# A four-layer graph network on eight cores: first row block, test steps and one weight pair rescheduled

### Which function is being tuned?

```python
x = layernorm(x + L0(x, adj, adj))      # (C @ dinv*(A+A.T)/2+I*dinv) @ x, C = adj
x = layernorm(x + L1(x, adj, ...))      # edge attention, masked by adj, softmax, sum over heads, @ x
x = layernorm(x + L2(x, adj, weight))   # 3-bit weights, 4-bit activations, relu, adj @ support
x = layernorm(x + L3(x, adj, W_q, ...)) # masked attention: softmax(scale * q @ k.T * adj) @ v, relu
```

### What does the change do?

1. The diagonal and the scalars are loaded over ScalarE's queue, no longer SyncE's; the first load of SyncE's queue is row block 0 of adj.
2. Blocks of x get semaphores of their own (`x_in0` to `x_in7`); the sum and B wait for adj alone.
3. The sum of block 0 is split: ScalarE sums columns 0 to 1023, VectorE the others, and VectorE adds the two.
4. For block 0 TensorE does the high halves of seven tiles first, then the low ones. `constants()` moves from behind block 2 to VectorE's start.
5. Three test steps (0, 1, 2) lie in the first stage, no longer four; step 3 goes to the second, and each tile there comes one step earlier in the order. Tiles 12 and 13, and 14 and 15, share a pair of slots.
6. In the first stage v2's low halves of tiles 8 and 9 come one tile later, the low half of a tile with a test comes between `symmetric` and `scaled`, `weight_deviation` ahead of the test.
7. The split of W_q moves from steps 14 and 15 of the second product to the third: ScalarE behind the first `turned`, VectorE behind `bias_pair`.

```diff
-CHECKS_FIRST = {10: 0, 11: 1, 13: 2, 14: 3}
-CHECKS_SECOND = [(n,) for n in range(4, 14)] + [(14, 15)]
-WEIGHTS_AT = (12, 12, 14, 14)
+CHECK_UNITS = tuple((n,) for n in range(12)) + ((12, 13), (14, 15))
+CHECKS_FIRST = {10: 0, 11: 1, 13: 2}
+WEIGHTS_AT = 12
...
         def _(sp):
-            sp.dma_start(a_diag, a["diag"]).then_inc(S("diag_in"), 16)
...
-                    sp.dma_start(x[:, n, :], a["x"][n * P:(n + 1) * P, :]).then_inc(arrived, 16)
+                    sp.dma_start(x[:, n, :], a["x"][n * P:(n + 1) * P, :]).then_inc(S(f"x_in{n % 8}"), 16)
...
         def _(act):
+            act.dma_start(a_diag, a["diag"]).then_inc(S("diag_in"), 16)
+            act.dma_start(mem.scal[:], a["scalars"]).then_inc(S("scalars_in"), 16)
...
             def summed(k):
                 act.wait_ge(S(f"rows_in{k % SLOTS}"), landed(k))
+                if k == 0:
+                    act.activation(unread[0][:, 0:HALF], stage[0][:, 0:HALF], ACT.Copy, accum_out=half_sums[:, 0:1])\
+                        .then_inc(S("half_sum"), 1)
+                    return
...
             for n in range(ROUNDS):
                 turned(OWN, n)
+            weight_high(1, 0)
+            weight_high(1, 1)
...
+            def first_sum():
+                dve.wait_ge(S("rows_in0"), landed(0))
+                chained(dve.tensor_reduce(half_sums[:, 1:2], stage[0][:, HALF:N], axis=AX.X, op=ALU.add))
+                dve.wait_ge(S("half_sum"), 1)
+                dve.tensor_tensor(row_sum[:, 0:1], half_sums[:, 0:1], half_sums[:, 1:2], ALU.add)\
+                    .then_inc(S("row_sum"), 1)
...
+            constants()
+            first_sum()
             b_rows(0)
...
             for k in range(1, T):
                 b_rows(k)
                 v1_low(k)
-                if k == 2:
-                    constants()
...
                 first_out(i)
+                if i == HT + 1:
+                    v2_low(HT)
+                if i == HT + 2:
+                    v2_low(HT + 1)
+                    weight_deviation()
                 if i == HT + 4:
                     weight_steps()
-                v2_low(i)
-                if i == HT + 2:
-                    weight_deviation()
                 if i in CHECKS_FIRST:
                     symmetric(CHECKS_FIRST[i])
+                if i >= HT + 2:
+                    v2_low(i)
+                if i in CHECKS_FIRST:
                     scaled(CHECKS_FIRST[i])
...
                     bias_pair()
+                    weight_low(1, 0)
+                    weight_low(1, 1)
...
+            def first_block():
+                pe.wait_ge(S("B_made"), 1)
+                for h in range(2):
+                    pe.wait_ge(S(("v1_high", "v1_low")[h]), 1)
+                    for j in range(RESIDENT):
+                        pe.matmul(psum[:, j, :], B[:, 0, j * P:(j + 1) * P], v1[:, 0, h, :], start=(h == 0), stop=False,
+                                  skip_group_check=True)
```

More of the change, by code:

```diff
@@ L60 @@
 T_BANKS, CI_BANK = (4, 5), 2
-CHECKS_FIRST = {10: 0, 11: 1, 13: 2, 14: 3}
-CHECKS_SECOND = [(n,) for n in range(4, 14)] + [(14, 15)]
-WEIGHTS_AT = (12, 12, 14, 14)
-WEIGHT_PARTS = ((0, 0), (0, 1), (1, 0), (1, 1))
+CHECK_UNITS = tuple((n,) for n in range(12)) + ((12, 13), (14, 15))
+CHECKS_FIRST = {10: 0, 11: 1, 13: 2}
+WEIGHTS_AT = 12
 VERDICT_AT = 4
@@ L270, in structured @@
     rho_sum = col(T)
+    half_sums = miss[:, 0:2]
     quarter, minus_quarter = col(), col()
@@ L283, in landed, with slot_part @@
     def landed(n):
-        return 16 * sum(2 if i < T else 1 for i in range(n % SLOTS, n + 1, SLOTS))
+        return 16 * sum(1 if i < T else len(CHECK_UNITS[(i - T) // 2]) for i in range(n % SLOTS, n + 1, SLOTS))
     CHECK = T
-    LOADS = CHECK + 2 * T
+    LOADS = CHECK + 2 * len(CHECK_UNITS)
+    FIRST_UNITS = len(CHECKS_FIRST)
+    unit_of = {i: u for u, unit in enumerate(CHECK_UNITS) for i in unit}
+    def slot_part(i, plain):
+        u = unit_of[i]
+        at = i * P if i == CHECK_UNITS[u][0] else 0
+        return stage[(CHECK + 2 * u + plain) % SLOTS][:, at:at + N - i * P]
     def turned_slot(i):
-        return stage[(CHECK + 2 * i) % SLOTS][:, i * P:N]
+        return slot_part(i, 0)
     def plain_slot(i):
-        return stage[(CHECK + 2 * i + 1) % SLOTS][:, i * P:N]
+        return slot_part(i, 1)
     def slot_free(n):
@@ L299, in slot_free @@
             return [("row_sum", n + 1), ("B_made", n + 1)]
-        i, plain = divmod(n - CHECK, 2)
-        return [("miss" if plain else "asym", i + 1)]
+        u, plain = divmod(n - CHECK, 2)
+        return [("miss" if plain else "asym", CHECK_UNITS[u][-1] + 1)]
     SECOND, THIRD = HT, HT + T
@@ L357, in _ @@
                     sp.dma_start(stage[n % SLOTS], a["adj"][n * P:(n + 1) * P, :]).then_inc(arrived, 16)
-                    sp.dma_start(x[:, n, :], a["x"][n * P:(n + 1) * P, :]).then_inc(arrived, 16)
+                    sp.dma_start(x[:, n, :], a["x"][n * P:(n + 1) * P, :]).then_inc(S(f"x_in{n % 8}"), 16)
                 else:
[L361 to L367, removed]
+                    u, plain = divmod(n - CHECK, 2)
+                    for i in CHECK_UNITS[u]:
+                        if plain:
+                            sp.dma_start(plain_slot(i), a["adj"][i * P:(i + 1) * P, i * P:N]).then_inc(arrived, 16)
+                        else:
+                            sp.dma_start(turned_slot(i), a["adjT"][i * P:(i + 1) * P, i * P:N]).then_inc(arrived, 16)
                 if n == SLOTS:
@@ L509, in v1_high @@
             def v1_high(k):
+                act.wait_ge(S(f"x_in{k % 8}"), 16 * (k // 8 + 1))
                 act.wait_ge(S("dz"), k + 1)
@@ L576, in _ @@
                     support(m - 2)
-                if 0 < m <= len(CHECKS_SECOND):
-                    for n in CHECKS_SECOND[m - 1]:
-                        squared(n)
+                if m and FIRST_UNITS + m <= len(CHECK_UNITS):
+                    for i in CHECK_UNITS[FIRST_UNITS + m - 1]:
+                        squared(i)
                 if m >= 2:
                     v3_high(m - 2)
-                for part, at in zip(WEIGHT_PARTS, WEIGHTS_AT):
-                    if m == at:
-                        weight_high(*part)
+                if m == WEIGHTS_AT:
+                    weight_high(0, 0)
+                    weight_high(0, 1)
             qT_out(T - 2)
@@ L706, in b_rows @@
                                   accum_out=count[:, k:k + 1]).then_inc(S("B_made"), 1)
+            def first_sum():
[4 more added lines that the diff above has]
+                    .then_inc(S("row_sum"), 1)
             def v1_low(k):
+                dve.wait_ge(S(f"x_in{k % 8}"), 16 * (k // 8 + 1))
                 dve.wait_ge(S("v1_high"), k + 1)
@@ L784, in symmetric @@
             def symmetric(i):
-                for n in (CHECK + 2 * i, CHECK + 2 * i + 1):
+                for n in (CHECK + 2 * unit_of[i], CHECK + 2 * unit_of[i] + 1):
                     dve.wait_ge(S(f"rows_in{n % SLOTS}"), landed(n))
@@ L962, in _ @@
                 summed_up(m)
-                checks = CHECKS_SECOND[m] if m < len(CHECKS_SECOND) else ()
+                checks = CHECK_UNITS[FIRST_UNITS + m] if FIRST_UNITS + m < len(CHECK_UNITS) else ()
                 for n in checks:
@@ L983, in _ @@
                     d_row_out()
-                for part, at in zip(WEIGHT_PARTS, WEIGHTS_AT):
-                    if m == at + 1:
-                        weight_low(*part)
+                if m == WEIGHTS_AT + 1:
+                    weight_low(0, 0)
+                    weight_low(0, 1)
             support(T - 2)
@@ L1241, in filler @@
                     last.then_inc(S("part_psum"), 1)
+            def first_block():
[5 more added lines that the diff above has]
+                                  skip_group_check=True)
             for k in range(T):
+                if k == 0:
+                    first_block()
                 pe.wait_ge(S("v1_low"), k + 1)
-                for j in range(RESIDENT):
+                for j in range(RESIDENT if k else 0):
                     for h in range(2):
```

### What did one profiled run look like?

The page is one execution under the profiler, slowest core; times in us unless marked ns, Lnnn a source line. Parts: engine busy times, 40 slices in busy tenths (PEclk is TensorE's granted clock), DMA queues, the critical chain, the costliest instruction groups (busy, mean ns, idle before and its releaser), DMA issues.

```text
span 388.7 us, 5365 instructions; the slowest of 8 cores (381.2 to 388.7 us)
## 1 busy us (share of the span) xinstructions
PE 356.8 (92%) x2022; PEld 174.0 (45%) x2022; DVE 272.6 (70%) x540; ACT 169.5 (44%) x226; POOL 64.9 (17%) x139
## 2 busy tenths in 40 slices
PE   2689899999999979899999989998998999999894
PEld 1234344444444434344444435553445665555441
DVE  0777574589777667799886666895757573776874
ACT  1665675632143462465653342424234143355440
POOL 5222223300000001111211111112033322101001
PEclk9899999999999999999999999999999999999998
DMA  7999999980035558666444114003645533100001
GB/s 205 317 306 273 334 320 324 335 285 2 0 112 180 175 155 185 169 187 189 131 116 129 55 43 135 29 29 135 187 141 185 195 137 135 29 1 2 0 2 55
DMA packets 16204, 57.53 MB, mean 148 GB/s; under 512 B 2201, under 2 KB 2993, under 8 KB 12978
## 3 DMA queue, kind: packets, MB, share of 16 engines
q1 hardware_dynamic: 12530, 45.12, 38.3%
q0 software_dynamic: 1344, 7.87, 6.0%
q10 hardware_dynamic: 2304, 4.20, 2.8%
HBM read 52.45 MB, written 4.73 MB: 147 GB/s over the span
## 4 chain that ended last, share of the span: by engine, by line
PE 36%; DVE 18%; DMA 10%; ACT 6%; issue 4%; POOL 3%; SPq 0%; DVEq 0%; POOLq 0%; ACTq 0%
PE psum L1266 16%; PE psum L1366 9%; DMA arena<-in_adj 6%; PE psum L1299 3%; DMA arena<-in_adjT,arena 2%; DMA arena<-in_W_qT 2%; DVE arena L795 2%; ACT arena L526 2%; DVE arena L788 2%; ACT arena L524 1%; PE psum L1426 1%; PE psum L1551 1%; PE psum L1479 1%; PE psum L1450 1%; ACT big L517 1%
## 5 line engine op out<-in xcount | busy, mean ns | idle before, releaser
L1266 PE MATMUL psum<-big 128*128 128x512 f16 x744 | 165.6, 379 | 2.2 <-DVE big L735 2.2
L1266 PEld LDWEIGHTS psum<-big 128*128 128x128 f16 x744 | 71.8, 98 | 85.6 <-DVE big L735 2.7
L1366 PE MATMUL psum<-big 128*128 128x512 f16 x256 | 58.7, 379 | 0.4 <-DVE arena L1014 0.4
L1247 PE MATMUL psum<-big 128*128 128x512 f16 x224 | 52.6, 388 | 6.7 <-DVE big L710 6.6
L1247 PEld LDWEIGHTS psum<-big 128*128 128x128 f16 x224 | 21.3, 100 | 36.8 <-DVE big L710 12.5
L1366 PEld LDWEIGHTS psum<-big 128*128 128x128 f16 x256 | 24.2, 98 | 26.7 <-DVE arena L1014 0.9
L506 ACT ACTIVATE big<-arena 128x2048 f32<-128x2048 f32 x16 | 30.4, 1902 | 10.0 <-DMA arena<-in_x 10.0
L553 ACT ACTIVATE arena<-psum,small 128x512 f32<-128x512 f32 x16 | 11.0, 687 | 44.1 <-PE psum L1299 40.7
L517 ACT ACTIVATE big<-arena,small 128x512 f16<-128x512 f32 x16 | 11.4, 720 | 41.2 <-DVE arena L730 32.9
L788 DVE SCALAR_TENSOR_TENSOR arena<-arena 128x2048 f32<-128x2048 f32 (+15 forms) x16 | 20.6, 1287 | 11.6 <-DMA arena<-in_adj 11.6
L710 DVE SCALAR_TENSOR_TENSOR big<-arena,small,big 128x512 f16<-128x512 f32 x16 | 12.0, 751 | 22.1 <-ACT big L511 22.1
(11 more groups left out here) (230 smaller groups left out, 443.6 us busy)
## 6 DMA issues: line engine op xcount, KB each, us to landing
arena<-in_adj SPq DMA_DIRECT2D x17, 1024.0 KB, 7.7
arena<-in_x SPq DMA_DIRECT2D x16, 256.0 KB, 9.1
x_scratch<-arena ACTq DMA_DIRECT2D x16, 256.0 KB, 3.8
arena<-row_scratch SPq DMA_DIRECT2D x1, 1024.0 KB, 12.6
arena<-in_adjT SPq DMA_DIRECT2D x1, 1024.0 KB, 11.9
big<-in_L_w SPq DMA_DIRECT2D x1, 1024.0 KB, 13.1
arena<-in_W_k SPq DMA_DIRECT2D x1, 1024.0 KB, 6.8
arena<-in_W_qT SPq DMA_DIRECT2D x1, 1024.0 KB, 6.7
```

The costliest lines, as they stand in the source:

```text
L1247: last = pe.matmul(psum[:, j, :], B[:, k, j * P:(j + 1) * P], v1[:, k, h, :], start=(k == 0 and h == 0), stop=(k == T - 1 and h == 1), ski ...
L1266: last = pe.matmul(psum[:, bank(s), :], B[:, k, i * P:(i + 1) * P], v[:, k, h, :], start=(k == first and h == 0), stop=(k == T - 1 and h = ...
L1366: last = pe.matmul(psum[:, bank(THIRD + t), :], b_turned(t, k), v3[:, k, h, :], start=(k == 0 and h == 0), stop=(k == T - 1 and h == 1), s ...
```

### What were the times without the change?

| what | before |
|---|---|
| median of 3 runs | 392.35 us |
| the profiled execution: its time / its span (slowest core, core 3) | 391.58 us / 388.7 us |
| spans of the 8 cores | 381.2 to 388.7 us |
| busy: TensorE matmul, VectorE, ScalarE, GpSimd | 356.8, 272.6, 169.5, 64.9 us |
| DMA share, 0 to 15 / 15 to 40 / 40 to 70 us | 0.81 / 0.97 / 1.00 |
| first stage, row sum on ScalarE (L506), one of 16 | 1.902 us |
| first stage, TensorE waiting for v1's low half (L1247) | 6.6 us in 6 waits |
| L788 and L795, a test step on VectorE, 16 of each | 20.6 and 21.5 us |

### What did the forecast say?

TensorE, busy 92% of the span, was taken to set the time, so its waits count. The terms 2.0 + 2.2 + 1.9 + 1.3 + 0.8 - 2.4 = 5.8 us led from 392.35 to 386.5 us, range 382.5 to 391 us.

### Did it help?

Change in run time: -1.4%.

The kernel after takes 387.83 us (median, 386.28 to 388.29), against 392.63 us for the kernel before, measured beside it: ratio 0.9864, 95% interval 0.982 to 0.9908. Executions of a kernel fall into a faster and a slower state; times and ratios here are of the faster one, and the one profile taken in the slower one, that of the kernel with the diagonal put back, is read for its first stage alone.

What follows compares the result with a forecast made beforehand.

Steps and rivals of the forecast that it cites:

- the wait for the last low half of v2: TensorE's L1266 wait: without the fourth first-stage test VectorE is ready in time, so 2.2 us goes.
- the wait for GpSimd's choice set-up: TensorE's wait at L1308: paired small tests spare the reload within the last step, so 1.9 us goes.
- A third term: Of the other 2.0 us of waits at L1299, 0.8 us booked as gone; early test steps still wait for loads.
- The three terms of the test steps: TensorE waits booked as gone through fewer first-stage tests and paired small ones: 2.2, 1.9 and 0.8 us.
- the start: First stage: first matmul 2 to 3 us earlier; 2.0 of the 6.6 us its products wait booked as gone.
- the first product ran at half rate: First stage, kernel before: the first product begins at 14.78 us, with 14 matmuls in 4.73 us.
- taking `constants()` out of block 2's VectorE work: First stage: later rows come earlier partly because constants() leaves the third row's VectorE work; no size of its own.
- The price of W_q: Low W_q pair, 2.34 us on VectorE, ahead of a projection and the gather's mask: 2.4 us of new waiting.
- 1.3 us of gain at the end of the second product: L1299's wait at 269.02 us, behind the W_q pair on ScalarE, goes because that pair moves: 1.3 us.

### Why was the prediction right, and where it was right for the wrong reason?

The prediction was 386.5 us, 5.8 us less than before; measured were 387.83 us, 4.8 us less. Direction and size were right; the terms behind them were not all.

**The main cause: the test steps.** With the test steps alone changed (three instead of four in the first stage, the last small ones paired in one pair of slots) the kernel took 387.83 us against 394.82 us, ratio 0.9836 (0.9786 to 0.9886), which is the whole gain of the change (0.9864). Two waits of TensorE went as forecast. First, the wait for the last low half of v2, which stood behind the fourth test on VectorE, forecast at 2.2 us. In the kernel before, core 3:

```profile
137.52 1.95 DVE L795 SCALAR_TENSOR_TENSOR arena<-arena,small 128x1664 f32<-128x1664 f32 x1
...
140.93 0.75 DVE L735 SCALAR_TENSOR_TENSOR big<-arena,small,big 128x512 f16<-128x512 f32 x1 [0.79 <-ACT big L517]
...
141.74 10.97 PE L1266 MATMUL psum<-big 128*128 128x512 f16 x50 [2.24 <-DVE big L735]
```

This wait was 1.0 to 2.2 us by the core and is gone on all. The stretch from the end of the first stage's row blocks to the first support product fell from 73.9 to 71.1 us, and to 71.1 us on every core. With it went 0.6 us of waiting for the weight's variance, which the prediction had not booked. Second, the wait for GpSimd's choice set-up, forecast at 1.9 us, is gone on every core, and by the mechanism that was forecast. In the kernel before the last test waited 3.25 us for its slot to be loaded again, and GpSimd and TensorE waited behind it:

```profile
228.00 0.29 DVE L788 SCALAR_TENSOR_TENSOR arena<-arena 128x128 f32<-128x128 f32 x1 [3.25 <-DMA arena<-in_adj]
...
232.03 0.77 POOL L456 IOTA arena<- 128x768 int32 x1 [6.61 <-DVE arena L795]
...
233.62 0.85 PE L1308 MATMUL psum<-arena,big 128*128 128x1 f16 x28 [1.91 <-POOL arena L462]
```

In the kernel after, core 7, the last two tests follow one another:

```profile
219.25 0.41 DVE L813 SCALAR_TENSOR_TENSOR arena<-arena 128x256 f32<-128x256 f32 x1
...
219.59 0.29 DVE L813 SCALAR_TENSOR_TENSOR arena<-arena 128x128 f32<-128x128 f32 x1
```

A third term, 0.8 us less waiting at the support products, isn't seen: these waits reach 3.2 us on single cores with the old test steps and with the new ones.

**What was too small: the price of a gap.** The three terms of the test steps came to 2.2 + 1.9 + 0.8 = 4.9 us in the prediction; the ratio 0.9836 of 394.82 us is 6.5 us, and its interval, 4.5 to 8.4 us, takes in the 4.9 us. The times alone don't show that the terms were too small, but the stretches show one that was missing. Between the kernel with the start alone changed, which has the old test steps, and the one with the test steps alone changed, the medians fell by 2.7 us up to the first support product, by 1.6 us from there to the neighbour counts, where the choice set-up had been waited for, and by 1.8 us behind them, where nothing was booked. There the low clock went. Behind the 1.9 us gap six of eight cores with the old steps had a granted clock of 0.50 (on one of them six matmuls in 2 us against eleven at 1.00 without the gap), and took 37.5 to 38.3 us to the third stage; the two cores that stayed at 1.00 took 36.4 us, the kernel without the gap 36.2 us. The Trainium skill, page "TensorE: Matmul & The Clock Gate", section "HAM oscillation — how this bites in real kernels", tells of a kernel whose waits for loads, longer than the gaps here, bring back the low clock, so that the matmuls behind them start at it. The traces agree in kind, with one reserve: the same gap left other cores at 1.00.

**The step that failed: the start.** "I expect the first matmul some 2 to 3 us earlier", said the prediction, and it booked 2.0 of the 6.6 us that the first stage's products wait on core 3 as gone (3.34 us of these stood ahead of the first product). The first product began at 14.7 us instead of 14.6 us, and the kernel with the start alone changed measured 394.58 us against 394.82 us, ratio 0.9992 (0.9966 to 1.0018), no gain. The prediction's reading that the first product ran at half rate holds in part: the 14 matmuls that took 4.73 us took 3.37 us in the kernel after. The waits inside the stage did shrink, but the wait of TensorE for GpSimd's work on the diagonal, ahead of the warm-up, grew from 7.2 to 7.8 us to 9.5 to 13.6 us by the core. The change moves the diagonal and the scalars to another queue, and the prediction had no term for when they would land there. On ScalarE's queue the diagonal was issued as early as before (0.88 us) but beside adj's first load (0.91 us), no longer ahead of it: the diagonal reached GpSimd at 4.8 to 9.0 us by the core instead of 2.6 to 3.2 us, and GpSimd's scales, the warm-up and the first block stood behind it; the scalars held up `constants()`, which now stood ahead of VectorE's half of the sum. The Trainium skill, page "DMA: Bandwidth & Descriptors", section "Issuing engines are not separate DMA queues", says that DMAs of all issuing engines run on the same 16 engines and interleave; these landing times agree, and the 8 KB paid for it.

That the diagonal was the cause is shown by two kernels that differ in it alone: with `constants()` back behind block 2 the first product began at 14.9 us, with the diagonal first in SyncE's queue again as well, in another session, at 12.7 us. Even then the stage ended only 0.6 us earlier than in the unchanged kernel after of that session (81.3 against 81.9 us); on core 0 the time was given back as waits for rows between 20 and 40 us, with the DMA engines full. What such an early start is worth stays open. The 1.6 us by which the profile after ended its first stage earlier (79.5 against 81.1 us) did not return in the later sessions: old and new start ended at 82.1 and 82.0 us in one, and the unchanged kernel after at 81.9 us in the other. Its eight cores moved 330 to 337 GB/s from 40 to 70 us in the execution that ended at 79.5 us and 317 to 329 GB/s in the one that ended at 81.9 us, with the DMA engines full in both. So the 1.6 us can't be booked to the start.

**`constants()`.** The prediction also held that taking `constants()` out of block 2's VectorE work would bring later rows forward. That isn't borne out: with it put back the first stage ended at 80.3 us, and at 81.9 us in a kernel of the same session with it ahead. As the stage end of the kernel after differs by 2.4 us between two executions (79.5 and 81.9 us), no effect either way is shown.

**The price of W_q: right in kind, and paid back.** A new wait of 2.4 us was booked ahead of the q projection, and 1.3 us of gain at the end of the second product. Measured: 2.2 us more up to the q projection (29.9 against 27.7 us), plus 1.7 us of low clock behind it on four of eight cores; and 0.9 us less ahead of it (35.4 against 36.3 us with the split put back). With the split put back alone the ratio was 0.9867, the same as with it moved (0.9864): part of the wait saved there turned up as waits of up to 1.1 us at the t projection. The net price is between 0.6 and 2.3 us by the traces, against 1.1 us in the prediction, and too small for the times here.

So the sum came out near by luck in part: 2.0 us booked for the start were not there, and test steps worth 1.6 us more than booked, by the middle value, stood against them.

### What carries over to other kernels?

A small load that many things wait for belongs at the head of the queue with the bulk loads, ahead of them; here another queue, issued just as early, brought it 2 to 6 us later. Where a stage is fed at the full rate of the DMA engines, look at what the end of the stage does before booking a gain at its start. In-order engines with several jobs are worth a look at each stretch's end: rearranging the tests on VectorE, one of them 3.8 us long, ahead of the hand-over between two products gave more here than the whole of the start, and a TensorE gap of 2 us cost nearly twice as much on the cores whose clock fell behind it. A wait that shrinks is no gain until it is clear that no other wait ahead of it grew.

### What did the runs show of the hardware?

- A 64-byte-per-partition load (8 KB) issued first, at 0.88 us, on ScalarE's queue beside adj's 1 MB loads was in use at 4.8 to 9.0 us by the core; at the head of SyncE's queue, issued at 0.91 us, at 2.6 to 3.7 us.
- A TensorE gap of 2.0 us at the q projection was followed by a granted clock of 0.50 to 0.51 on cores 0, 4, 6 and 7 and of 1.00 on the other four, in the same execution of the same kernel; TensorE had been busy for 1.0 of the 3 us ahead on all eight. With `constants()` put back the same gap was followed by 1.00 on all eight cores. A gap of 1.9 us ahead of the neighbour counts was followed by 0.50 on six of eight cores.
- With the DMA engines full (share 0.99 to 1.01), the eight cores each moved 330 to 337 GB/s from 40 to 70 us in one execution of the kernel after and 317 to 329 GB/s in another.
- The kernel before took 392.63, 394.82 and 394.88 us (medians) in three sessions; differences of less than 2 us can only be read within one session.
